# A symmetric gram computed from the diagonal on, with the blocks below it transposed from products with adj

**Trace summary.** One profiled execution on the slowest core, in us unless ns is written; L12 is line 12 of the kernel. 1 busy time (PEld: TensorE's weight loads), 2 busy tenths in 40 slices (PEclk: granted clock), 3 DMA queues, 4 the chain that ended last, 5 costly groups with the idle time before them and its releaser, 6 DMA issues.

```text
span 809.4 us, 11770 instructions
## 1 busy us (share of the span) xinstructions
PE 752.9 (93%) x3712; PEld 618.0 (76%) x3712; DVE 564.1 (70%) x1284; ACT 509.6 (63%) x1273; POOL 578.3 (71%) x452
## 2 busy tenths in 40 slices
PE   4958779999899999999999999999989999999997
PEld 3746668887678788888687788888777878888885
DVE  5746556778878666586968775676887966666663
ACT  6743546576785666577767554667678556565562
POOL 1206378893846888897474979988383888889986
PEclk9978999999999999999999999999999999999999
DMA  9980300004453360001643542000454320000001
GB/s 342 326 325 1 130 1 1 1 2 155 161 178 104 104 235 1 1 0 57 210 150 107 181 139 95 1 1 1 159 206 131 108 101 27 0 1 2 1 1 52
DMA packets 34254, 76.91 MB, mean 95 GB/s; under 512 B 1296, under 2 KB 17680, under 8 KB 34192
## 3 DMA queue, kind: packets, MB, share of 16 engines
q1 hardware_dynamic: 34192, 76.16, 27.2%
HBM read 71.96 MB, written 4.19 MB: 94 GB/s over the span
## 4 chain that ended last, share of the span: by engine, by line
PE 68%; DVE 13%; ACT 10%; issue 5%; POOL 3%; DMA 1%; POOLq 0%; ACTq 0%; DVEq 0%
PE gram L370 24%; PE ysum L392 21%; PE ysum L401 11%; PE stage L417 8%; PE stage L419 4%; DVE ew L475 3%; POOL mov_lo L760 2%; ACT mov_hi L638 2%; ACT squares L722 2%; ACT val L656 2%; DVE stage L553 2%; ACT h_sb L656 1%; DVE bn L492 1%; DVE mov_lo L484 1%; DVE pair L508 1%
## 5 line engine op out<-in xcount | busy, mean ns | idle before, releaser
L760 POOL TENSOR_TENSOR mov_lo<-ew,mov_hi 128x512 fp32r<-128x512 f32 x384 | 489.4, 1310 | 175.4 <-ACT mov_hi L638 155.4
L475 DVE SCALAR_TENSOR_TENSOR ew<-gram,rnorm,adjt_sb 128x512 f32<-128x512 f32 x384 | 268.2, 743 | 128.6 <-PE gram L370 110.4
L638 ACT ACTIVATE mov_hi<-ew 128x512 fp32r<-128x512 f32 x384 | 224.7, 629 | 177.2 <-DVE ew L475 117.0
L392 PE MATMUL ysum<-mov_hi,sta_hi 128*128 128x512 f32 x512 | 174.1, 411 | 11.8 <-POOL sta_lo L772 6.5
L392 PE MATMUL ysum<-mov_hi,sta_lo 128*128 128x512 f32 x512 | 164.4, 392 | 0.0
L401 PE MATMUL ysum<-mov_lo,sta_hi 128*128 128x512 f32 x512 | 159.0, 393 | 2.0 <-DVE mov_lo L484 1.3
L370 PE MATMUL gram<-ht_lo,ht_hi 128*128 128x512 f32 x384 | 126.7, 391 | 0.0
L370 PE MATMUL gram<-ht_hi,ht_lo 128*128 128x512 f32 x384 | 123.5, 393 | 1.8 <-DVE ew L475 1.7
L370 PE MATMUL gram<-ht_hi 128*128 128x512 f32 x384 | 122.8, 391 | 0.0
L392 PEld LDWEIGHTS ysum<-mov_hi,sta_hi 128*128 128x128 f32 x512 | 91.1, 190 | 36.7 <-issue 23.9
L401 PEld LDWEIGHTS ysum<-mov_lo,sta_hi 128*128 128x128 f32 x512 | 95.5, 188 | 28.4 <-POOL mov_lo L760 4.5
(11 more groups left out here) (43 smaller groups left out, 623.4 us busy)
## 6 DMA issues: line engine op xcount, KB each, us to landing
adj_sb<-in_adj SPq DMA_DIRECT2D x32, 1024.0 KB, 5.3
adjt_sb<-in_adj_t SPq DMA_DIRECT2D x32, 1024.0 KB, 4.9
x_sb<-in_x SPq DMA_DIRECT2D x8, 512.0 KB, 6.2
out<-x_sb SPq DMA_DIRECT2D x8, 512.0 KB, 3.2
cst<-in_consts SPq DMA_DIRECT2D x1, 640.0 KB, 5.1
```

Source lines behind the costliest of these rows:

```text
L392: mm = nc.tensor.matmul(ysum[:, part], sta[:, q * P:(q + 1) * P], mov_hi[:, s % RING_HI, part], start=(q == 0 and sta is hi), stop=False)
L475: nc.vector.scalar_tensor_tensor(out=ew[:, c % RING_EW, cols], in0=gram[:, c % 2, cols], scalar=rnorm[plan.cos_index[f, g] % 4][:, q:q + 1 ...
L638: nc.scalar.activation(mov_hi[:, s % RING_HI, cols], ew[:, c % RING_EW, cols], ACT.Copy)\
L760: nc.gpsimd.tensor_tensor(mov_lo[:, s % RING_LO, cols], ew[:, c % RING_EW, cols], mov_hi[:, s % RING_HI, cols].bitcast(F32), ALU.subtract)\
```

**Old kernel.**

- measured time, median of 3: 820.14 us (815.98 to 823.96)
- the profiled execution: 811.21 us, span 809.4 us
- granted TensorE clock, mean: 0.986
- TensorE busy: 752.9 us (93%)
- VectorE busy: 564.1 us (70%)
- GpSimd busy: 578.3 us (71%)
- ScalarE busy: 509.6 us (63%)
- chain that ended last: PE 68%, DVE 13%, ACT 10%, issue 5%, POOL 3%, DMA 1%

**Reference program.**

```python
def _adapt_conv(h, edge_weight, W, b, is_last):
    h = h @ W + b
    norm = jnp.linalg.norm(h, axis=-1, keepdims=True)
    nh = h / jnp.maximum(norm, EPS)
    cos = jnp.einsum('bij,bkj->bik', nh, nh)
    ew = edge_weight * cos
    h = jnp.einsum('bpq,bqc->bpc', ew, h)
    if not is_last:
        h = jax.nn.relu(h)
    return h
...
h = jnp.maximum(_layernorm(x, axis=-1), 0.0)
x = x + _L0_gnn_ref(h, adj, adj, L0_gnn_W, L0_gnn_b)
h = jnp.maximum(_layernorm(x, axis=-1), 0.0)
x = x + _L1_gnn_ref(h, adj, L1_gnn_W0, L1_gnn_b0, ...)
```

**Patch.** With start = 256 * (q // 2) for row tile q, TensorE computes only the gram's columns from start on (1024, 768, 512 or 256 columns). VectorE multiplies them by adj transposed into `ew`, as before, and also multiplies the columns right of the diagonal pair by the block of adj itself into a new tile `mirror`; TensorE transposes its 128x128 blocks into columns 0 to start of the gram buffer of a later row tile. ScalarE takes those columns times 1/norm straight into `mov_hi`, and VectorE (in place of GpSimd) makes their `mov_lo`; a gram buffer is free after that. GpSimd makes `mov_lo` from column start on. The tile of adj transposed holds, for each row pair, the columns from start on and the blocks of adj; the bytes loaded are the same. The ring of adj tiles for the plain sums has four single tiles in place of three pairs.

```diff
-RING_HI, RING_LO, RING_EW, ADJ_PAIRS = 3, 3, 3, 3
+RING_HI, RING_LO, RING_EW, RING_ADJ = 3, 3, 3, 4
...
-        adj_sb = sb("adj_sb", [P, 2 * ADJ_PAIRS, N])
-        adjt_sb = [sb(f"adjt_sb{i}", [P, NT, N]) for i in range(2)]
+        adj_sb = sb("adj_sb", [P, RING_ADJ, N])
+        adjt_sb = [sb(f"adjt_sb{i}", [P, NT * N]) for i in range(2)]
+        mirror = sb("mirror", [P, 2 * N])
...
+        def straight(s):
+            return 2 * P * (s % NT // 2)
+        def two_ews(s):
+            return straight(s) == 0
...
+        def row_pair(j):
+            first = sum(2 * (14 - 4 * k) * P for k in range(j))
+            return first, (14 - 4 * j) * P, (8 - 2 * j) * P
+        def times(g, q):
+            first, size, own = row_pair(q // 2)
+            first += size * (q % 2)
+            return adjt_sb[g % 2][:, first:first + own], adjt_sb[g % 2][:, first + own:first + size]
+        def mirror_block(p, q):
+            return {0: q - 2, 1: q + 4, 2: q + 8, 3: q - 4 if q < 6 else q, 4: 2 + 6 * (q - 6),
+                    5: 3 + 6 * (q - 6)}[p]
+        def mirror_row(p):
+            if p < 2:
+                at = mirror[:, 6 * P * p:6 * P * (p + 1)]
+                return at.rearrange("p (r c) -> p r c", r=2)
+            if p == 2:
+                return mirror[:, 12 * P:16 * P].rearrange("p (r c) -> p r c", r=2)
+            runs = mirror[:, 0:12 * P].rearrange("p (r c) -> p r c", r=2)
+            return runs[:, :, {3: slice(0, 2 * P), 4: slice(2 * P, 3 * P), 5: slice(3 * P, 4 * P)}[p]]
...
+                    if k >= RING_ADJ:
+                        old = k - RING_ADJ
+                        sp.wait_ge(lo_dve, dve_lows(NT * plan.pos[plan.sums[old // NT]] + old % NT) + 1)
+                    ring = k % RING_ADJ
+                    sp.dma_start(adj_sb[:, ring, :], rows(adj, g)[:, j, :]).then_inc(adj_in[ring], 16)
...
+                    first, size, own = row_pair(j)
+                    pair_at = adjt_sb[g % 2][:, first:first + 2 * size].rearrange("p (t c) -> p t c", t=2)
+                    sp.dma_start(pair_at[:, :, :own], rows(adj_t, g)[:, 2 * j:2 * j + 2, N - own:])\
                         .then_inc(adjt_in[g % 2][j], 16)
+                    if own < size:
+                        if g > 1:
+                            sp.wait_ge(mirror_done, mirrors(cos_item(NT * plan.pos[3, g - 2] + 2 * j + 1)) + 1)
+                        sp.dma_start(pair_at[:, :, own:], rows(adj, g)[:, 2 * j:2 * j + 2, N - own + 2 * P:])\
+                            .then_inc(adjt_in[g % 2][j], 16)
...
-            def cosines(s, portion=slice(0, 6)):
+            def cosines(s, portion=(0, 1)):
 
                 q, (f, g) = s % NT, phase(s)
                 c = cos_item(s)
                 i = plan.cos_index[f, g] % 2
                 hi, lo = ht_hi[i], ht_lo[i]
-                if c >= 2 and portion.start == 0:
-                    pe.wait_ge(ew_done, 2 * c - 2)
+                if c >= 2 and 0 in portion:
+                    if two_ews(c - 2):
+                        pe.wait_ge(ew_done, ews(c - 1))
+                    else:
+                        pe.wait_ge(lo_dve, dve_lows(item_of(c - 2)) + 1)
                 cols = slice(q * P, (q + 1) * P)
                 products = [(lo, hi), (hi, lo), (hi, hi)]
+                halves = [h for h in range(2) if straight(s) < (h + 1) * HALF]
                 if q == 0:
-                    order = [(p, h) for h in range(2) for p in products]
+                    order = [(p, h) for h in halves for p in products]
                 else:
-                    order = [(p, h) for p in products for h in range(2)]
-                for (sta, mov), h in order[portion]:
+                    order = [(p, h) for p in products for h in halves]
+                middle = 3 if len(order) == 6 else 2
+                for n, ((sta, mov), h) in enumerate(order):
+                    if (0 if n < middle else 1) not in portion:
+                        continue
                     if q == 0 and (sta, mov) == products[0]:
                         pe.wait_ge(stage_read[h], stage_nth["tr", (f, g)] + 1)
-                    part = slice(h * HALF, (h + 1) * HALF)
+                    part = slice(max(h * HALF, straight(s)), (h + 1) * HALF)
                     mm = nc.tensor.matmul(gram[:, c % 2, part], sta[:, cols], mov[:, part],
                                           start=(sta is lo), stop=(sta is hi and mov is hi))
-                if portion.stop == 6:
+                if 1 in portion:
+                    if straight(s) > 0:
+                        pe.wait_ge(mirror_done, mirrors(c // NT * NT + straight(s) // P))
+                    for p in range(straight(s) // P):
+                        b = mirror_block(p, q)
+                        mm = nc.tensor.transpose(gram[:, c % 2, p * P:(p + 1) * P],
+                                                 mirror[:, b * P:(b + 1) * P], ident)
                     mm.then_inc(cos_done, 1)
...
+            def times_below(s):
+                q, (f, g) = s % NT, phase(s)
+                src = gram[:, cos_item(s) % 2, straight(s) + 2 * P:]
+                nc.vector.tensor_tensor(mirror_row(q), src.rearrange("p (r c) -> p r c", r=2),
+                                        times(g, q)[1].rearrange("p (r c) -> p r c", r=2), ALU.mult)\
+                    .then_inc(mirror_done, 1)
             def times_adj(s):
                 q, (f, g) = s % NT, phase(s)
                 c = cos_item(s)
                 if f == 1 and q % 2 == 0:
-                    dve.wait_ge(adjt_in[g % 2][q // 2], 16 * (g // 2 + 1))
+                    dve.wait_ge(adjt_in[g % 2][q // 2], (32 if q < NT - 2 else 16) * (g // 2 + 1))
                 if q == 0:
                     i, n = norm_of(f, g)
                     dve.wait_ge(r_done[2 + i], n + 1)
                 dve.wait_ge(cos_done, c + 1)
+                own, _ = times(g, q)
+                start = straight(s)
+                if two_ews(s):
+                    times_below(s)
                 if c >= RING_EW:
-                    old = c - RING_EW
-                    wait_low(dve, NT * plan.pos[plan.cos_order[old // NT]] + old % NT)
-                for _, _, cols in HALVES:
+                    old = item_of(c - RING_EW)
+                    eng_lows = pool_lows(old) + (2 if two_ews(old) else 1)
+                    dve.wait_ge(lo_pool, eng_lows)
+                for cols in ([slice(0, HALF), slice(HALF, N)] if two_ews(s) else [slice(start, N)]):
                     nc.vector.scalar_tensor_tensor(out=ew[:, c % RING_EW, cols], in0=gram[:, c % 2, cols],
                                                    scalar=rnorm[plan.cos_index[f, g] % 4][:, q:q + 1],
-                                                   in1=adjt_sb[g % 2][:, q, cols], op0=ALU.mult, op1=ALU.mult)\
-                        .then_inc(ew_done, 1)
+                                                   in1=own[:, cols.start - start:cols.stop - start],
+                                                   op0=ALU.mult, op1=ALU.mult).then_inc(ew_done, 1)
+                if not two_ews(s) and q < NT - 2:
+                    times_below(s)
+            def mirrored_low(s):
+                q, (f, g) = s % NT, phase(s)
+                c = cos_item(s)
+                part = slice(0, straight(s))
+                dve.wait_ge(hi_done, 2 * s + 1)
+                if s >= RING_LO:
+                    dve.wait_ge(item_done, s - RING_LO + 1)
+                nc.vector.scalar_tensor_tensor(out=mov_lo[:, s % RING_LO, part], in0=gram[:, c % 2, part],
+                                               scalar=rnorm[plan.cos_index[f, g] % 4][:, q:q + 1],
+                                               in1=mov_hi[:, s % RING_HI, part].bitcast(F32),
+                                               op0=ALU.mult, op1=ALU.subtract).then_inc(lo_dve, 1)
 
...
-                if 0 <= s + LO_AHEAD < SLOTS and lo_on_dve(s + LO_AHEAD):
+                if 0 <= s + LO_AHEAD < SLOTS and not is_cos(s + LO_AHEAD):
                     low_part(s + LO_AHEAD)
+                if 0 <= s + HI_AHEAD < SLOTS and is_cos(s + HI_AHEAD) and not two_ews(s + HI_AHEAD):
+                    mirrored_low(s + HI_AHEAD)
...
                     c = cos_item(s)
-                    for h, _, cols in HALVES:
-                        act.wait_ge(ew_done, 2 * c + h + 1)
-                        nc.scalar.activation(mov_hi[:, s % RING_HI, cols], ew[:, c % RING_EW, cols], ACT.Copy)\
+                    start = straight(s)
+                    if two_ews(s):
+                        for h, _, cols in HALVES:
+                            act.wait_ge(ew_done, ews(c) + h + 1)
+                            nc.scalar.activation(mov_hi[:, s % RING_HI, cols], ew[:, c % RING_EW, cols], ACT.Copy)\
+                                .then_inc(hi_done, 1)
+                    else:
+                        q, (f, g) = s % NT, phase(s)
+                        if q == 2:
+                            i, n = norm_of(f, g)
```

(91 more changed lines are left out.)

**Forecast.** TensorE was taken to set the pace in the cos slots. New waits of 36 to 72 us against 35 us saved were put at about 10 us on the slow side: 830 us, range 795 to 868.

**Outcome.** The edit cost 10.4% of the run time.

The changed kernel takes 904.16 us (median of 4, 901.99 to 905.73) against 818.06 us for the kernel before: ratio 1.1042, 95% interval 1.0968 to 1.1115, slower by 86 us.

What follows compares the result with a forecast made beforehand.

Steps and rivals of the forecast that it cites:

- its term for new waits: In each of 24 cos phases, VectorE preparation bursts stop TensorE: 1.5 to 3 us of new waits, 36 to 72 us.
- 35 us saved on TensorE: In cos slots, fewer gram columns less added transposes save 0.18 us per item on the mean, 192 items, 35 us.
- 104 us more on VectorE, hence about as loaded as TensorE: VectorE gains some 0.54 us per item, 564 to about 668 us; outside sum phases about as loaded as TensorE.
- Bursts of preparation stop TensorE: Eight `val` of 341 ns or two `ht_lo` of 685 ns on VectorE now stop TensorE, where a whole buffer stood between.
- Transposes with 0.4 to 1.3 us of slack to the mirror product: Transposes of row tiles 2, 4 and 6 need `mirror` of the tile before, with some 0.4 to 1.3 us slack.

Runs made afterwards that it cites:

- the heavier work alone: Changed kernel with GpSimd writing the low part as zeros, plus a VectorE stand-in instruction from constants, without waits: 861.93 us, ratio 1.0565 to the kernel before.

**Why the prediction had the side right and the size wrong.**

**The main cause is the low part of the transposed columns, which went from GpSimd to VectorE.** With that low part alone taken off VectorE (GpSimd writes zeros in its place, and gram buffers no longer wait for it) the kernel takes 810.14 us, ratio 0.9978, in place of 1.1042. The larger part is not work but being held: at its place VectorE stands still for ScalarE's copy and for TensorE's sums, 149.0 us in all, and the preparation that comes behind it in program order is late. With the two waits alone put back, and no work, the kernel takes 874.61 us, ratio 1.0720; with the low part left on VectorE but made one slot later, 850.13 us, ratio 1.0478.

**The step of the prediction that failed is its term for new waits**: 1.5 to 3 us in each of the 24 phases with cosines (a phase is eight row tiles of one layer), 36 to 72 us in all. Measured in the profiled executions, those phases take 90.9 us more with the low part on VectorE than without it, 3.8 us each. The saving was also put too high and the ring of adj tiles was left out. By ratio, the waits and work of the low part came to about 86 us where 830 us holds 45 (10 us over the kernel before, and the 35 saved), the saving to 18 us in place of 35, and the ring to 16 us in place of nothing: 41, 17 and 16 us, which is the distance from 830 to 904. The prediction's own terms do not give 830 either: 36 to 72 less 35 is 1 to 37 us on the slow side, with its middle at 19 and not 10.

- **35 us saved on TensorE: the price right, the saving half of it.** The gram's columns and the transposes were costed from rows of 512-column matmuls and small transposes. With the low part off VectorE, a quiet phase (one without preparation for another graph in it) takes 23.4 us in place of 24.7, with TensorE busy throughout: 1.3 us a phase, which would be 31 us over 24 phases. But the nine phases around the plain sums are 9.9 us longer in that run than in the kernel before, the other 15 are 20.2 us shorter, and 10.3 us are left.
- **104 us more on VectorE, hence about as loaded as TensorE: the work right, the load not.** By the rows of its groups VectorE's products and low parts grew by 111.8 us; its busy time as a whole rose by 76 us to 640.2, 71% of the longer span. In a quiet phase it is busy for 18.9 of 24.9 us, TensorE for 24.0. In the nine phases around the plain sums VectorE was busy for two thirds to three quarters of the time: it was waiting, not full.
- **Bursts of preparation stop TensorE: right as a mechanism, and the term that was too small.** The prediction counted TensorE waiting for a busy VectorE. It did not count that VectorE would itself be stopped, by ScalarE's own bursts (3.2 us of normalising ahead of one copy) and by TensorE's sums, so that three engines take turns waiting for each other. The new part goes into a ring of three buffers one slot earlier than GpSimd's did, so its buffer is only just being freed. In the nine phases the changed kernel is 65.3 us longer than the kernel before; without the low part they are 9.9 us longer, with the two waits alone put back 58.3 us.
- **Transposes with 0.4 to 1.3 us of slack to the mirror product: a real wait without a price.** TensorE waits 24.7 us there, but with the transposes fed from data that was ready the kernel takes 892.55 us, ratio 1.1007 against 1.1042, and the intervals overlap. TensorE then waited longer in other places, 23.7 us in place of 16.1 for gram buffers among them.
- **The ring: left out of the sum.** Four single adj tiles in place of three pairs, alone in the kernel before, cost 2.0% (1.53 to 2.52): 826.26 us.
- **The clock: left out of the sum.** The mean granted clock fell from 0.986 to 0.952. After an idle stretch of TensorE of 3.0 us the granted clock was 0.50 and matmuls of 512 columns started 427 ns apart, the lower of its two levels, against 227 ns. The Trainium skill, "TensorE: Matmul & The Clock Gate" (What's actually happening; Wait — 56ns, not 53.3ns?), knows two levels of this clock and gives 426.7 ns from start to start at the lower one; the rows agree. The changed kernel and the run with the low part off VectorE issue the same number of TensorE instructions, 4000; TensorE was busy for 765.4 us in the one and 727.1 in the other. The clock alone was not tried. With the two waits alone put back its mean fell as far, to 0.955, and three phases of one kind in that run took 30.1, 31.7 and 33.8 us at 1.00, 0.95 and 0.90. That suggests that the loss by the waits holds a part that is the clock's; at full clock that phase still took 30.1 us, against 24.4 in the kernel before and 28.7 (at 0.94) without the low part.

By ratio the account is: the ring +2.0 points, columns and transposes about -2.2 (0.9978 against 1.0202, which also holds what waits they bring, and takes the ring to cost there what it costs alone), the low part on VectorE +10.6; sum 10.4.

Open is how the part that the waits do not explain divides between work and late gram buffers. It shows in the quiet phase: 23.4 us without the low part, 23.5 with its waits alone, 24.0 with the heavier work alone, 24.8 to 24.9 with the low part whole, early or late. With the low part made later TensorE's only wait in such a phase is 1.2 us for the gram buffer that this low part frees, so late buffers have a share there; no run has them alone. With the low part made later the kernel as a whole is 5.0 points above the run without it. The heavier work, 1.6 times as long and with GpSimd slowed by it, cost 5.9 points with no buffer depending on it. Waits (7.4) and that work (5.9) do not add up to 10.6; why was not tried.

**What to carry to other kernels.**

Before moving work to an engine with room in its busy share, list what the new instruction will wait for, and what stands behind it in program order: two waits in the wrong place, and no work, cost 7.4 points here, on an engine that was busy for 64% of the time. Work with late inputs belongs at a place in the program where they have long come; moving this one instruction a slot later gave back half of the loss, though it freed its buffer later. And a wait that the profile names at the bottleneck is not a saving until something has been run without it: here 24.7 us of it were worth nothing that could be measured.

**What was not expected of the hardware.**

A VectorE instruction with both inputs in SBUF, put in as a stand-in for the low part, was slowed when GpSimd worked beside it. With 512 columns it took 0.73 to 0.74 us the three times that GpSimd did nothing meanwhile, and 1.60 us on the mean (1.07 to 2.04) the 22 times that GpSimd worked all through; the real low part, with one input in PSUM, takes 747 ns on the mean. GpSimd's own 512-column subtraction took 1307 ns against 1042 in the run without the stand-in, while those of 256 and 768 columns kept their times (613 and 1483 ns against 614 and 1470). The Trainium skill, "SBUF — State Buffer" (Who interferes with whom), says that an instruction of VectorE with two SBUF inputs contends with a GpSimd instruction that reads SBUF; the 512-column rows of these two runs agree with it.
